# A pre-norm transformer layer on one core: when the second batch's statistics, the output weight's adapter and the first TensorE work are issued

## The chip, the cores and the metric

The kernel runs on 1 of the 8 cores of one Trainium2 chip. The metric is the device time of one execution in microseconds (us). Before the change three runs gave 944.48, 947.76 and 948.05 us, median 947.76. Engines are called TensorE (PE in the profile), VectorE (DVE), ScalarE (ACT), GpSimd (POOL) and SyncE (SP, here only a queue of DMAs).

## The reference

`x` is 4 batches of 512 tokens with 512 values, f32. Two residual parts follow each other:

```python
def lora_linear(x, W, b, Bm, Am):                 # rank 16
    out = jnp.einsum('bld,od->blo', x, W) + b
    upd = jnp.einsum('blr,or->blo', jnp.einsum('bld,rd->blr', x, Bm), Am)
    return out + 0.5 * upd

xn = layernorm(x)
q, k, v = (split16(lora_linear(xn, W, b, B, A)) for W, b, B, A in (q, k, v))   # 16 heads of 32
attn = softmax(einsum('bhqd,bhkd->bhqk', q, k) * 32 ** -0.5)
x = x + lora_linear(merge(attn @ v), Wo, bo, Bo, Ao)

h = silu(layernorm(x) @ w_gate) * (layernorm(x) @ w_up)    # 2048 wide
x = x + keep_2_largest_of_4(h) @ w_down
```

What is computed around the change: the layer norm of the second batch (mean, variance, scaling, transposition), and the output weight with its adapter folded in, `Wo' = Wo + 0.5 * (B^T A^T)`, which is first needed by the output projection of batch 0.

## The kernel before

**Precision.** Weights and activations are split into a high part (f32r) and a lower part, the rest of the subtraction, and each product is made of three: high x high, high x low, low x high (`three`, L384 to L387). ScalarE makes the high parts, VectorE or GpSimd the lower ones.

**Prologue (up to about 50 us).** ScalarE loads the adapters (`lora_raw`), makes their high part, and POOL the lower one (L768); TensorE waits for this (L573). Each weight then gets its adapter in four chunks `c`: TensorE multiplies the adapter's parts (`lora`, L488, three products with 16 rows and 512 columns), DVE adds the result times 0.5 to the raw weight (`add_lora`, L1080), ScalarE takes the high part (`weight_hi`) and POOL (L755) or DVE (`weight_lo`, L1087) the lower one. The order is q and k together, then v, then o; o's come at L601 (chunks 0 and 1) and L610 (chunks 2 and 3), with `add_lora(3, ...)` on DVE between the first reductions, `weight_hi(3, ...)` on ScalarE before the loop and `weight_lo(3)` on POOL before the loop. Beside this run the normalisation of batch 0 and the projections of the first groups.

**Attention loop.** `n` runs over 16 groups: 4 batches of 4 groups, each of 4 heads. A group has 16 units `u`: 4 key tiles times 4 heads. In each unit TensorE makes one score product (L508; the row maxima and a row of ones lie in the same stack, so that the maximum is subtracted by the product), ScalarE the exponential (L942), and POOL adds the probabilities of the key tiles (L801) for the sum. Every fourth unit TensorE multiplies the probabilities by v (`weigh`, L540), at u = 4 it makes the sums of the group before (L554). The rest of the unit slots is filled by hand, with the same tables read by all engines:
- `windows(n)`: four projections per group (12 products each) at u = 1, 2, 3 of each quarter. In group 0 they are q of group 2, v tile 2, k of group 2, v tile 3. All but the very first go through one bank, so each waits until its predecessor has been read: q and k by ScalarE (high part) and then DVE (`qk_lo`, L1066, which frees the bank), v by ScalarE alone.
- `max_units(n)`: the units at which TensorE makes the four 32-row products of the maxima (`maxima`, L522) into four banks, which DVE reduces (`reduce`, L1073). The next maxima wait for this reduction (`m_done`). At u = 11 the maxima are transposed, ScalarE copies them and stores them as a row into the stack by a DMA on its own queue (L860); the scores of the next group wait for it.
- batch 1's statistics: in group 0 (`BN0_AT`, `AGGR0_AT`) DVE makes four `bn_stats` at u = 2 and 3, the aggregates and the variance at u = 3, POOL the reciprocal deviation (`inverse_deviation(1)`) before the adds of key tile 2, DVE the four normalisations at u = 7, 10, 11 and 14. TensorE transposes the result in group 1 (`LN_FIRST_AT`, u = 8, 10, 12, 14), ScalarE and DVE split it. For the other batches this is done in the last group of a batch.
- the output projection of batch b - 1 and its residual, in later groups of batch b. The first one waits for `w_lo_done[3]`.

After the attention of all batches the gate, up and down projections run, which this change does not touch.

Each engine has one instruction order, so a wait stops whatever is written behind it. SP issues the stack's DMAs (twelve per group), the loads of x and the rest; none of its code is touched.

Of the kernel before, what the change touches and what calls it, by code (L numbers as in the profile page):

```python
# [5 lines left out]
P = 128  # L6
F32 = mybir.dt.float32
# [40 lines left out]
O_LO_AT = ({14: (1,)}, {}, {10: (2,), 14: (1,)}, {10: (1,)})  # L48
BN_AT, AGGR_AT = {2: (0,), 3: (1,), 14: (2, 3)}, 15
NORMALISE_AT = {3: 0, 5: 1, 10: 2, UNITS + 2: 3}  # L50
BN0_AT, AGGR0_AT, NORMALISE0_AT = {2: (0, 1), 3: (2, 3)}, 3, {7: (0,), 10: (1,), 11: (2,), 14: (3,)}
LN_AT = {3: (0, 1, 2), 7: (3,)}
LN_FIRST_AT = {8: 0, 10: 1, 12: 2, 14: 3}
DN_HI_AT = (2, 4, 5, 6)
UP_PART, GATE_PART = slice(1, 2), slice(0, 1)
GU_LO_AT = {UNITS * n + u: what for n, u, what in (
    (NG - 3, 6, (0, UP_PART)), (NG - 3, 10, (1, UP_PART)), (NG - 2, 2, (2, UP_PART)), (NG - 2, 5, (0, GATE_PART)),
    (NG - 2, 8, (3, UP_PART)), (NG - 2, 11, (1, GATE_PART)), (NG - 1, 1, (2, GATE_PART)), (NG - 1, 5, (3, GATE_PART)))}
LN1_PE_AT = {8: 0, 10: 1, 12: 2, 14: 3}


# [43 lines left out]


def max_units(n):
    return (0 if n else 2, 6, 9 if n % GROUPS == 1 else 8, 13 if n == 1 else 12)


def maxima_at(n, u):
# [5 lines left out]
def block_kernel(nc, x, wqkvo, lora, bias_cols, bo_rows, w_gu, w_down, out):  # L117
# [3 lines left out]
    with ExitStack() as ctx:  # L121
        def sb(name, at_kb, shape, dt=F32):
            return nc.alloc_sbuf_tensor_at(name, [P] + shape, dt, offset=start + int(at_kb * 1024))
# [19 lines left out]
        x_res = sb("x_res", 192, [2, D])  # L143
        lora_raw = sb("lora_raw", 192, [2, D])
        lora_lo = sb("lora_lo", 192, [2, D], F32R)
        lora_hi = sb("lora_hi", 168, [2, D], F32R)
        o_raw = sb("o_raw", 196, [2, L])
        recip = sb("recip", 200, [L])
        bo_sb = sb("bo_sb", 202, [D])
# [43 lines left out]
        ps_s, ps_m, ps_o, ps_pj = banks[0:2], banks[2:6], banks[6], (banks[7], banks[6])  # L193

        ps_maxT, ps_ln, ps_sum = ps_m[0], (ps_m[0], ps_m[1], ps_m[2], ps_m[1]), ps_m[3]
        ps_lora = [[banks[i] for i in of] for of in ((0, 2, 0, 2), (1, 3, 4, 5), (0, 1, 0, 1), (0, 1, 0, 1))]
        ps_ln0 = (banks[4], banks[5], banks[7], banks[6])
        ps_gate0, ps_ln1, ps_sum_last = banks[2:6], banks[7], banks[7]
        ps_o_tail = (banks[6], banks[7], banks[4], banks[5])
# [183 lines left out]
        def _(pe):  # L383
# [179 lines left out]
            def lora_vo(m, c):  # L563

                if c >= 2:
                    pe.wait_ge(lora_done[m], c - 1)
                elif m == 3:
                    pe.wait_ge(lora_done[2], c + 3)
                for term in range(3):
                    lora(m, c, term)  # L570


            pe.wait_ge(lora_lo_done, 1)  # L573
            for c in range(2):
# [23 lines left out]
                if c == 0:  # L598
                    maxima(0, 1)
            maxima(0, 2)  # L600
            for c in range(2):  # L601
                lora_vo(3, c)
            pe.wait_ge(w_lo_done[2], KT)
            for c in range(KT):
                project_v(("v", 0), c)
# [1 line left out]
            for c in range(KT):  # L607
                project_v(("v", 1), c)
            transpose_max(0)
            for c in range(2, KT):  # L610
                lora_vo(3, c)

            pe.wait_ge(lora_done[3], KT)
            maxima(1, 0)
            pe.wait_ge(consts_ready, 3 + RING)

            for n in range(NG):
                b, slot = divmod(n, GROUPS)
                for u in range(UNITS):
                    scores(n, u)  # L620
                    if u % GH == 0 and (n or u):
                        weigh(*((n, u // GH - 1) if u else (n - 1, KK - 1)))
                    if u == SUM_UNIT and n:

                        sums(n - 1)
                    if u in max_units(n):
                        ahead, t = maxima_at(n, u)
                        if ahead < NG:
                            if slot == 1 and b and u // GH in (1, 2):
                                pe.wait_ge(ln_done, TT * (b + 1) + 2 + u // GH)  # L630
                            if u // GH == 1 and n:
                                pe.wait_ge(sum_kept, n)
                            maxima(ahead, t)
                    if slot == 1 and b and u == 2 * GH + 1 or n == 2 and u == 0:
                        pe.wait_ge(ln_done, TT * (b + 2))
                    key = windows(n)[u // GH]
                    if key and u % GH in PROJECT_AT:
                        for c in PROJECT_AT[u % GH]:
                            project(key, c)
                    if n == 1 and u in LN_FIRST_AT:  # L640

                        t = LN_FIRST_AT[u]
                        wait_free(pe, ("k", 3))
                        if t:
                            pe.wait_ge(ln_done, TT + t)
                        transpose_x(1, t, ps_ln1)
                    if slot == 1 and b and u in LN_AT:

                        for t in LN_AT[u]:
                            if n + 1 < NG:  # L650
                                pe.wait_ge(m_done, TT * (n + 1) + 2 + u // GH)
                            transpose_x(b + 1, t, ps_ln[t])
                    if n == NG - 1 and u in LN1_PE_AT:
                        t = LN1_PE_AT[u]
                        wait_free(pe, ("up", J - 1))
                        if t:
                            pe.wait_ge(ln_done, TT * (BATCHES + 1) + t)
                        transpose_x(BATCHES + 1, t, ps_ln1)
                    if u == MAX_T_UNIT and n + 1 < NG:
                        transpose_max(n + 1)  # L660
# [78 lines left out]
        def _(pool):  # L739
# [40 lines left out]
                pool.wait_ge(consts_ready, 3 + i)  # L780
                nc.gpsimd.memset(stacks[i][STACK:STACK + 1, 1, :, :].bitcast(F32), 1.0).then_inc(consts_ready, 1)
            pool.wait_ge(consts_ready, 3 + RING)
            weight_lo(3)
            for n in range(NG):
                b, slot = divmod(n, GROUPS)
                if slot in (1, 2) and b:
                    for t in range(2 * slot - 2, 2 * slot):
                        add_bias(b - 1, t)
                for kt in range(1, KK):
                    if n == 0 and kt == 2:  # L790
                        inverse_deviation(1)
                    for j in range(GH):
                        pool.wait_ge(exp_done, UNITS * n + GH * kt + j + 1)
# [21 lines left out]
        def _(act):  # L815
# [92 lines left out]
            weight_hi(2, 3)  # L908
            k_hi(1)
            keep_v(0)  # L910
            weight_hi(3, 0)
            weight_hi(3, 1)
            keep_v(1)
            max_row(0)
            store_row(0)
            weight_hi(3, 2)
            weight_hi(3, 3)

            for n in range(NG):
                b, slot = divmod(n, GROUPS)  # L920
                for u in range(UNITS):
# [21 lines left out]
                        .then_inc(exp_done, 1)  # L943
                    if u == 1 and n:
                        keep_o(n - 1)
                    if u == MAX_T_UNIT + 1 and n + 1 < NG:
                        store_row(n + 1)
                    for back in O_HI_AT[slot].get(u, ()):
# [85 lines left out]
        def _(dve):  # L1034
# [48 lines left out]
            def weight_lo(m, c):  # L1083
# [3 lines left out]
                nc.vector.tensor_tensor(w_lo[m][:, c], w_raw[m][:, c], w_hi[m][:, c].bitcast(F32), ALU.subtract)\  # L1087
                    .then_inc(w_lo_done[m], 1)

            def keep_sum(n):  # L1090

                dve.wait_ge(sum_ready, n + 1)
                if n:
                    dve.wait_ge(o_norm, n)
                nc.vector.transpose(recip[:], (ps_sum_last if n == NG - 1 else ps_sum)[:]).then_inc(sum_kept, 1)
# [74 lines left out]
            qk_lo(("q", 1))  # L1170
            qk_lo(("k", 1))
            reduce(0, 2)
            add_lora(3, 0)
            add_lora(3, 1)
            reduce(0, 3)
            add_lora(3, 2)
            add_lora(3, 3)
            reduce(1, 0)

            for n in range(NG):  # L1180
                b, slot = divmod(n, GROUPS)
                for u in range(UNITS):
# [11 lines left out]
                    if slot == 1 and b and u == 4:  # L1194
                        for t in range(TT - 1):
                            ln_lo(b + 1, t, ps_ln[t])
                    if u == SUM_UNIT and n:
                        keep_sum(n - 1)
                    if u in max_units(n):
# [10 lines left out]
                    if n == 0 or slot == GROUPS - 1 and b < LAST:  # L1210
# [3 lines left out]
                            x_stats(layer, t, x_in[:, t, :])  # L1214
                        if u == (AGGR_AT if n else AGGR0_AT):
                            aggregate(layer)
                    if n == 0:
                        for t in NORMALISE0_AT.get(u, ()):
                            normalise(1, t)
                    if b and UNITS * slot + u in NORMALISE_AT:  # L1220
                        normalise(b + 1, NORMALISE_AT[UNITS * slot + u])
                    if UNITS * n + u in GU_LO_AT:
# [175 lines left out]
```

## Time and profile before

| | |
|---|---|
| median of three runs | 947.76 us |
| profiled execution | 949.43 us |
| its span (first to last instruction) | 947.5 us |
| mean granted TensorE clock | 0.993 |
| busy: TensorE, its weight loads, DVE, ACT, POOL | 923.3, 671.4, 614.8, 354.8, 313.1 us |

The span is what the profile's times refer to; the execution takes 1.9 us more. The granted clock is a share of 2.4 GHz; 0.5 is 1.2 GHz. In the rows a line like "L385 PE MATMUL" is one instruction or a run of equal ones (x4), with its start and duration; matmuls are pipelined, so a full-rate product of 512 columns lasts 0.39 us but the next one starts 0.23 us later. In brackets stands the idle time before it and what ended it.

### The profile page before, as it was taken

The page shows a single profiled execution, that of the slowest core. Times are in us where ns is not written, and L with a number is a line of the kernel's source. Part 1 is how long each engine was busy: PE and PEld are TensorE (multiplying, and loading weights), DVE is VectorE, ACT ScalarE, POOL GpSimd, SP SyncE. Part 2 cuts the span into 40 slices and gives each one's busy share as a digit, 9 for nine tenths or more (in the row PEclk, how much of TensorE's full clock was granted, in tenths as well). Part 3 has the DMA queues.
Part 4 walks back from the last instruction along what each step waited for, and adds up shares of the span by engine and source line. Part 5 has one row for each costly group of instructions (what it writes and reads, how often), then busy time and mean ns, then how long its engine had stood idle before and what let it go on. Part 6 is the DMA issues. An engine that isn't in the chain of part 4 may idle for free.

```text
span 947.5 us, 11963 instructions
## 1 busy us (share of the span) xinstructions
PE 923.3 (97%) x4416; PEld 671.4 (71%) x4416; DVE 614.8 (65%) x757; ACT 354.8 (37%) x577; POOL 313.1 (33%) x241
## 2 busy tenths in 40 slices
PE   4989899999999999999999999999999999999998
PEld 3655455655665566567888888888888888888886
DVE  6765777677767777877767555644765365557437
ACT  3335555555555555663322312213212213122120
POOL 4446777787778777882100000000000000000000
PEclk9979999999999999999999999999999999999999
DMA  6522423352336236701302101002010002010012
GB/s 255 115 64 67 112 68 90 89 157 68 90 90 156 68 90 178 223 4 42 111 1 71 64 1 44 1 1 78 12 45 1 0 24 66 1 45 23 23 44 89
DMA packets 27304, 65.66 MB, mean 69 GB/s; under 512 B 4720, under 2 KB 4976, under 8 KB 25456
## 3 DMA queue, kind: packets, MB, share of 16 engines
q1 hardware_dynamic: 26592, 64.25, 24.1%
q8 instruction: 36, 0.59, 0.3%
q10 hardware_dynamic: 656, 0.66, 0.2%
q14 instruction: 20, 0.16, 0.1%
HBM read 32.25 MB, written 7.34 MB: 42 GB/s over the span
## 4 chain that ended last, share of the span: by engine, by line
PE 93%; DVE 5%; ACT 1%; DMA 1%; issue 0%; POOL 0%; DVEq 0%; POOLq 0%
PE bank L385 16%; PE bank L386 15%; PE bank L387 15%; PE max_banks L385 9%; PE max_banks L386 9%; PE max_banks L387 9%; PE bank L508 7%; PE bank L540 6%; PE max_banks L522 3%; DVE neg_max L1073 2%; PE max_banks L554 1%; PE bank L488 1%; PE bank L496 1%; PE max_banks L496 1%; DMA lora_raw<-lora_in 1%
## 5 line engine op out<-in xcount | busy, mean ns | idle before, releaser
L942 ACT ACTIVATE probs<-bank 128x512 f32<-128x512 f32 x256 | 152.2, 596 | 115.0 <-PE bank L508 114.6
L801 POOL TENSOR_TENSOR p_sum<-p_sum,probs 128x512 f32<-128x512 f32 x128 | 175.0, 1392 | 13.8 <-ACT probs L942 12.7
L1073 DVE TENSOR_REDUCE neg_max<-max_banks 128x4 f32<-128x2048 f32 x64 | 146.6, 2291 | 34.7 <-PE max_banks L522 34.0
L801 POOL TENSOR_TENSOR p_sum<-probs 128x512 f32<-128x512 f32 x64 | 84.3, 1347 | 82.3 <-PE max_banks L554 72.0
L508 PE MATMUL bank<-stack 97*128 97x512 f32 x256 | 110.6, 433 | 0.1
L1251 DVE TENSOR_TENSOR h<-max_banks,silu 128x512 f32<-128x512 f32 x30 | 20.7, 691 | 92.4 <-PE max_banks L387 92.3
L818 ACT ACTIVATE hT_hi<-h 128x2048 fp32r<-128x2048 f32 x15 | 28.8, 1917 | 133.7 <-PE bank L387 85.1
L385 PE MATMUL bank<-xn2T_hi,gu_hi 128*128 128x512 f32 x192 | 74.8, 390 | 0.0
L385 PE MATMUL max_banks<-xn2T_hi,gu_hi 128*128 128x512 f32 x192 | 74.8, 390 | 0.0
L387 PE MATMUL max_banks<-xn2T_hi,gu_lo 128*128 128x512 f32 x192 | 74.7, 389 | 0.0
L387 PE MATMUL bank<-xn2T_hi,gu_lo 128*128 128x512 f32 x192 | 74.7, 389 | 0.0
L386 PE MATMUL bank<-xn2T_lo,gu_hi 128*128 128x512 f32 x192 | 74.7, 389 | 0.0
L386 PE MATMUL max_banks<-xn2T_lo,gu_hi 128*128 128x512 f32 x192 | 74.7, 389 | 0.0
L508 PEld LDWEIGHTS bank<-stack 97*128 97x128 f32 x256 | 48.4, 190 | 37.1 <-issue 14.0
L540 PE MATMUL bank<-probs,v_sb 128*32 128x512 f32 x512 | 68.2, 604 | 1.2 <-ACT probs L942 0.7
L974 ACT ACTIVATE silu<-max_banks 128x512 f32<-128x512 f32 x34 | 20.2, 597 | 122.4 <-PE max_banks L387 122.4
L1251 DVE TENSOR_TENSOR h<-bank,silu 128x512 f32<-128x512 f32 x30 | 20.6, 688 | 65.4 <-PE bank L387 65.3
L982 ACT ACTIVATE h_abs<-h 128x512 f32<-128x512 f32 x64 | 39.8, 626 | 42.5 <-DVE h L1251 42.5
L1297 DVE TENSOR_TENSOR hT_lo<-h,hT_hi 128x2048 fp32r<-128x2048 f32 x15 | 34.4, 2292 | 31.7 <-ACT hT_hi L818 31.7
L385 PE MATMUL max_banks<-dn_hi,hT_hi 128*128 128x512 f32 x120 | 47.1, 392 | 0.0
L387 PE MATMUL max_banks<-dn_hi,hT_lo 128*128 128x512 f32 x120 | 46.7, 390 | 0.0
L386 PE MATMUL max_banks<-dn_lo,hT_hi 128*128 128x512 f32 x120 | 46.7, 389 | 0.0
(173 smaller groups left out, 1955.3 us busy)
## 6 DMA issues: line engine op xcount, KB each, us to landing
stack<-qk_parts SPq DMA_DIRECT2D x192, 128.0 KB, 2.4
gu_raw<-w_gu_in SPq DMA_DIRECT2D x16, 512.0 KB, 3.6
x_in<-x_in SPq DMA_DIRECT2D x8, 512.0 KB, 5.3
x_res<-x_in SPq DMA_DIRECT2D x16, 256.0 KB, 3.0
dn_raw<-w_down_in SPq DMA_DIRECT2D x4, 1024.0 KB, 4.9
x_dram<-x_res SPq DMA_DIRECT2D x12, 256.0 KB, 2.4
x_in<-x_dram SPq DMA_DIRECT2D x6, 512.0 KB, 8.6
y<-x_dram SPq DMA_DIRECT2D x3, 1024.0 KB, 7.5
```

The lines of the kernel that those rows point to most:

```text
L385: nc.tensor.matmul(dst, a_hi, b_hi, start=first, stop=False)
L386: nc.tensor.matmul(dst, a_hi, b_lo, start=False, stop=False)
L387: return nc.tensor.matmul(dst, a_lo, b_hi, start=False, stop=last)
L508: nc.tensor.matmul(ps_s[u % 2][:], held[0:STACK + 1, 1, j, kt * P:(kt + 1) * P], held[0:STACK + 1, 0, j, :], start=True, stop=True).then_i ...
L540: mm = nc.tensor.matmul(ps_o[j * HD:(j + 1) * HD, :], v_sb[:, kt, head * HD:(head + 1) * HD], probs[:, kt % 2, j, :], start=kt == 0, stop= ...
L801: nc.gpsimd.tensor_tensor(p_sum[:, j, :], a, probs[:, kt % 2, j, :], ALU.add)\
L818: return nc.scalar.activation(dst, src, ACT.Copy)
L942: nc.scalar.activation(probs[:, kt % 2, j, :], ps_s[u % 2][:], ACT.Exp, scale=SCALE)\
L982: nc.scalar.activation(h_abs[:, j, :], h[:, j, :], ACT.Abs).then_inc(abs_done, 1)
L1073: nc.vector.tensor_reduce(neg_max[:, n % 2, t:UNITS:TT], max_banks[:], AX.X, ALU.max, negate=True)\
L1251: nc.vector.tensor_tensor(h[:, j, :], src, silu[:, j % 2, :], ALU.mult).then_inc(h_ready, 1)
L1297: nc.vector.tensor_tensor(hT_lo[:], h[:], hT_hi[:].bitcast(F32), ALU.subtract).then_inc(hT_lo_done, 1)
```

## The change

- TensorE multiplies the identity by itself 16 times (128x128, f32, into bank 6) before it waits for the adapters.
- Batch 1's statistics go from u = 2, 3 of group 0 to u = 9, 10 (aggregates at 11), the reciprocal deviation one key tile later on POOL, the normalisations to u = 1, 3, 5, 7 of group 1.
- The output weight's adapter goes from the prologue into group 1: products at u = 3 and u = 15 into two of the maxima's banks, adds on DVE one unit later, high parts on ScalarE at u = 5, 6 of group 1 and u = 2, 3 of group 2, lower parts on DVE instead of POOL at u = 3, 5, 7, 11 of group 2. The adapters' high part moves from the place of `p_sum` to that of `oT_hi`.
- The first maxima of group 2 go from u = 0 to u = 2 and, like those of group 1 behind u = 3, wait for the adds.

```diff
-BN0_AT, AGGR0_AT, NORMALISE0_AT = {2: (0, 1), 3: (2, 3)}, 3, {7: (0,), 10: (1,), 11: (2,), 14: (3,)}
+BN0_AT, AGGR0_AT, NORMALISE0_AT = {9: (0, 1), 10: (2, 3)}, 11, {1: 0, 3: 1, 5: 2, 7: 3}
+O_WEIGHT_LO_AT = (3, 5, 7, 11)
+LORA_O_UNIT = 3
+LORA_O_AT = {LORA_O_UNIT: (0, 1), 15: (2, 3)}
+WARM_UP = 16
 def max_units(n):
-    return (0 if n else 2, 6, 9 if n % GROUPS == 1 else 8, 13 if n == 1 else 12)
+    return (2 if n in (0, 2) else 0, 6, 9 if n % GROUPS == 1 else 8, 13 if n == 1 else 12)
-        lora_hi = sb("lora_hi", 168, [2, D], F32R)
+        lora_hi = sb("lora_hi", 152, [2, D], F32R)
-        ps_lora = [... ((0, 2, 0, 2), (1, 3, 4, 5), (0, 1, 0, 1), (0, 1, 0, 1))]
+        ps_lora = [... ((0, 2, 0, 2), (1, 3, 4, 5), (0, 1, 0, 1), (3, 4, 3, 4))]
 TensorE, lora_vo
-                elif m == 3:
-                    pe.wait_ge(lora_done[2], c + 3)
 TensorE, prologue
+            pe.wait_ge(consts_ready, 3)
+            for _ in range(WARM_UP):
+                nc.tensor.matmul(banks[6][:, 0:P], ident[:], ident[:], start=True, stop=True)
             pe.wait_ge(lora_lo_done, 1)
...
             maxima(0, 2)
-            for c in range(2):
-                lora_vo(3, c)
...
             transpose_max(0)
-            for c in range(2, KT):
-                lora_vo(3, c)
-            pe.wait_ge(lora_done[3], KT)
             maxima(1, 0)
+            pe.wait_ge(lora_done[2], KT)
 TensorE, loop
+                            if n == 2 or n == 1 and u > LORA_O_UNIT:
+                                pe.wait_ge(lora_done[3], 2 * n)
                             maxima(ahead, t)
...
+                    if n == 1 and u in LORA_O_AT:
+                        pe.wait_ge(m_done, TT * 2 + 2 if u < UNITS // 2 else TT * 3 + 1)
+                        for c in LORA_O_AT[u]:
+                            lora_vo(3, c)
 POOL
-            weight_lo(3)
-                    if n == 0 and kt == 2:
+                    if n == 0 and kt == KK - 1:
                         inverse_deviation(1)
 ScalarE: weight_hi(3, 0 .. 3) out of the prologue
+                    if n == 1 and u in (5, 6):
+                        weight_hi(3, u - 5)
+                    if n == 2 and u in (2, 3):
+                        weight_hi(3, u)
 DVE: add_lora(3, 0 .. 3) out of the prologue
+            def weight_o_lo(c):
+                dve.wait_ge(w_hi_done[3], c + 1)
+                nc.vector.tensor_tensor(w_lo[3][:, c], w_raw[3][:, c], w_hi[3][:, c].bitcast(F32), ALU.subtract)\
+                    .then_inc(w_lo_done[3], 1)
+                    if UNITS * n + u - 1 - UNITS in LORA_O_AT:
+                        for c in LORA_O_AT[UNITS * n + u - 1 - UNITS]:
+                            add_lora(3, c)
+                    if n == 2 and u in O_WEIGHT_LO_AT:
+                        weight_o_lo(O_WEIGHT_LO_AT.index(u))
...
-                    if n == 0:
-                        for t in NORMALISE0_AT.get(u, ()):
-                            normalise(1, t)
+                    if n == 1 and u in NORMALISE0_AT:
+                        normalise(1, NORMALISE0_AT[u])
```

## Rows read from the trace of the kernel before

**Rows 1.** The page, busy time of each engine

```profile
PE 923.3 (97%) x4416; PEld 671.4 (71%) x4416; DVE 614.8 (65%) x757; ACT 354.8 (37%) x577; POOL 313.1 (33%) x241
```

**Rows 2.** Windows: from:to, length, busy PE, PEld, DVE, ACT, POOL, clock, DMA

```profile
47.00:50.40 3.40, 2.62 (x15) 1.36 (x13) 1.38 (x2) 1.84 (x4) 1.37 (x2) 1.00 0.93 184
50.40:53.80 3.40, 3.40 (x14) 1.99 (x10) 2.29 (x1) 1.80 (x4) 2.05 (x2) 0.52 0.72 282
...
60.60:64.00 3.40, 3.04 (x9) 1.76 (x10) 0.49 (x2) 0.60 (x1) 0.26 (x1) 0.52 0.00 0
...
80.60:103.50 22.90, 19.87 (x121) 10.62 (x117) 14.93 (x14) 13.17 (x24) 14.49 (x12) 1.00 0.28 63
```

**Rows 3.** Timeline, the first work of PE

```profile
10.68 0.63 PE L488 MATMUL bank<-lora_hi,lora_lo 16*128 16x512 f32 x2
...
12.52 1.97 PE L496 MATMUL max_banks<-ident,x_in 128*128 128x128 f32 x8
```

**Rows 4.** Chain of waits in group 0: start, us, what

```profile
56.29 2.39 DVE stats L1036 x4
...
60.25 0.66 DVE qk_parts L1066
```

**Rows 5.** Timeline of PE in group 0, the probs products and the wait between

```profile
56.60 1.06 PE L540 MATMUL bank<-probs,v_sb 128*32 128x512 f32 x8
...
60.96 0.79 PE L385 MATMUL bank<-w_hi_v,xnT_hi 128*128 128x512 f32 x1 [2.85 <-DVE qk_parts L1066]
...
68.20 1.06 PE L540 MATMUL bank<-probs,v_sb 128*32 128x512 f32 x8
...
73.66 1.06 PE L540 MATMUL bank<-probs,v_sb 128*32 128x512 f32 x8
```

**Rows 6.** Timeline, group 0, u = 8 to 13: maxima, their reduction, the product of u = 13

```profile
69.20 0.50 PE L522 MATMUL max_banks<-qk_parts 32*128 32x512 f32 x4
...
69.76 2.29 DVE L1073 TENSOR_REDUCE neg_max<-max_banks 128x4 f32<-128x2048 f32 x1 [0.46 <-PE max_banks L522]
...
75.43 0.40 PE L385 MATMUL bank<-w_hi_v,xnT_hi 128*128 128x512 f32 x1
```

**Rows 7.** Timeline, batch 0's normalisations, and group 2, u = 6 to 9

```profile
11.21 2.14 DVE L1052 TENSOR_SCALAR x_in<-x_in,mv,rstd 128x512 f32<-128x512 f32 x4
...
111.66 2.29 DVE L1073 TENSOR_REDUCE neg_max<-max_banks 128x4 f32<-128x2048 f32 x1 [1.06 <-PE max_banks L522]
...
116.30 0.50 PE L385 MATMUL bank<-xnT_hi,w_hi_q 128*128 128x512 f32 x1
```

**Rows 8.** Timeline of PE, the output adapter's first product and what follows its six

```profile
39.58 0.39 PE L488 MATMUL bank<-lora_hi 16*128 16x512 f32 x1
...
41.04 0.50 PE L385 MATMUL bank<-w_hi_v,xnT_hi 128*128 128x512 f32 x1
```

**Rows 9.** Timeline, the end of the prologue

```profile
48.28 0.60 ACTq L860 DMA_DIRECT2D stack<-row_max  x1
...
49.95 0.50 PE L522 MATMUL max_banks<-qk_parts 32*128 32x512 f32 x4 [0.78 <-DVE w_raw_o L1080]
```

**Rows 10.** DMA issues up to 140 us: KB each, median us to landing

```profile
stack<-row_max ACTq DMA_DIRECT2D x4, 8.0 KB, 1.9
```

**Rows 11.** The tile w_raw_o: duration ns min/median/max, first and last start

```profile
L1080 DVE SCALAR_TENSOR_TENSOR w_raw_o<-bank,w_raw_o x4: 682/687/692, 42.7 to 49.2; 128x512 f32<-128x512 f32 x4
L818 ACT ACTIVATE w_hi_o<-w_raw_o x4: 623/626/630, 44.6 to 49.9; 128x512 fp32r<-128x512 f32 x4
```

**Rows 12.** Timeline, the change from group 1 to group 2

```profile
100.34 2.28 DVE L1073 TENSOR_REDUCE neg_max<-max_banks 128x4 f32<-128x2048 f32 x1
...
102.33 1.06 PE L540 MATMUL bank<-probs,v_sb 128*32 128x512 f32 x8 [0.70 <-ACT probs L942]
```

**Rows 13.** Lines L1087 and L1113: duration ns min/median/max, first and last start

```profile
L1087 DVE TENSOR_TENSOR w_lo_k<-w_raw_k,w_hi_k x2: 683/688/692, 24.2 to 24.8; 128x512 fp32r<-128x512 f32 x2
...
L1113 DVE SCALAR_TENSOR_TENSOR oT_lo<-o_raw,bias,oT_hi x16: 741/1426/1832, 118.4 to 437.7; 128x512 fp32r<-128x512 f32 x16
```

More of the change, by code:

```diff
@@ L195, in block_kernel @@
         ps_maxT, ps_ln, ps_sum = ps_m[0], (ps_m[0], ps_m[1], ps_m[2], ps_m[1]), ps_m[3]
-        ps_lora = [[banks[i] for i in of] for of in ((0, 2, 0, 2), (1, 3, 4, 5), (0, 1, 0, 1), (0, 1, 0, 1))]
+        ps_lora = [[banks[i] for i in of] for of in ((0, 2, 0, 2), (1, 3, 4, 5), (0, 1, 0, 1), (3, 4, 3, 4))]
         ps_ln0 = (banks[4], banks[5], banks[7], banks[6])
@@ L910, in _ @@
             keep_v(0)
-            weight_hi(3, 0)
-            weight_hi(3, 1)
             keep_v(1)
@@ L915, in _ @@
             store_row(0)
-            weight_hi(3, 2)
-            weight_hi(3, 3)
             for n in range(NG):
@@ L1172, in _ @@
             reduce(0, 2)
-            add_lora(3, 0)
-            add_lora(3, 1)
             reduce(0, 3)
-            add_lora(3, 2)
-            add_lora(3, 3)
             reduce(1, 0)
```

## The prediction

> **What bounds the kernel now.** I read the page's busy time first: TensorE is busy for 97% of the span [rows 1], so over most of it only a cut in its work or a rise of its clock would count. The edits, however, all lie in the first 125 us. There I read the windows for stretches where it is not busy or its granted clock is near half, then the chain of waits, then the timeline around each moved instruction.
>
> The windows show two stretches at 0.52 of full clock (1.2 GHz instead of 2.4): 50.4 to 53.8, behind one in which TensorE was busy 2.62 of 3.40 us, some 1.4 us of it with adapter products of 16 rows, and 60.6 to 64.0 [rows 2]. They show 1.00 before 23 us as well, yet adapter products there last 0.63 us each [rows 3], at full clock 0.39 [rows 8]; I go by durations there. The chain names the cause of the second stretch: DVE does four bn_stats of batch 1, the aggregates and the variance from 56.29 to 60.25, and only then frees group 2's query bank [rows 4]. TensorE waits 2.85 us for it and goes on at 60.96 [rows 5]. What follows in group 0 is nearly back to back.
>
> **The sum, part by part** (minus is a gain).
>
> *Statistics out of u = 2, 3 of group 0.* The units 4 to 7 took 11.60 us from one probs product to the next (56.60 to 68.20). The units 8 to 11, with the same 12 projection products and one set of maxima, took 5.46 (68.20 to 73.66) [rows 5]. What is above that, 6.14 us, is 2.85 of wait and 3.29 of low clock. Without the statistics DVE frees the bank right after ScalarE's copy, at about 57.9, when TensorE ends its scores anyway. I take all of it: -6.1. If only the wait goes and the low clock stays, -2.85.
>
> *The same statistics at u = 9 to 11.* They now sit between the reduction of u = 8 and the freeing of group 2's key bank, which TensorE needs at u = 13. From those maxima to that product it has 6.23 us (69.20 to 75.43) [rows 6]. DVE needs 0.56 to the start of the reduction, 2.29 for it, 3.96 for statistics, aggregates and variance and 0.70 to free the bank [rows 4, 6]: 7.51. A new wait of 1.3 us: +1.3. Were it hidden it would be 0; were the reduction of u = 12 to come late too, 2.3.
>
> *Batch 1's four normalisations, into group 1, u = 1 to 7*: 0.54 us each (four take 2.14) and in DVE's gaps ahead of u = 8; at 111.66 it waits 1.06 us for TensorE in the same place of group 2 [rows 7]. rstd, one kt later on POOL, is ready units before. Zero, and 0.5 if one gap were gone. They write x_in, whose next load waits for its transposes as now.
>
> *Output adapter out of the prologue.* Six products of 0.23 us each stand between 39.58 and 41.04 [rows 8], so what is behind comes 1.4 earlier; the later six and their adds kept the maxima of group 1 waiting until 49.95. But the first scores wait for the row of maxima too: issued on ScalarE's queue at 48.28 [rows 9], and such a row lands after 1.9 us [rows 10], at 50.2, against scores right behind those maxima, at 50.4. The row moves by the first six products alone, less 0.1 for a reduction that then ends last. I take -1.3. The bounds are 0 (another transfer ahead of it) and -2.8 (both six). TensorE idles for some 2 us there instead of running adapter products, so I leave the low clock of 50.4 to 53.8 as it is. No DMA is moved; SP's issues follow the banks that they wait for.
>
> *Six products at u = 3 of group 1.* TensorE is back to back there; 6 x 0.23 and the switches seen around them [rows 8] make +1.5. DVE's two adds (0.69 each) and ScalarE's two copies (0.63) [rows 11] lie in idle time; 0 for them, 0.7 if a bank is freed behind one.
>
> *Six products at u = 15 of group 1.* They wait for the reduction of the maxima issued at u = 13, which ends at 102.62; TensorE, idle for 0.70 us, would go on with probs products at 102.33 [rows 12]. Adapter products from 102.7 to 104.2 and one score product put those at 104.4: 2.1 later. Queued behind this wait are the scores of group 2, whose exps ScalarE then has later by as much. The maxima of u = 0 go to u = 2 and are work either way. +2.1, between 1.5 (no wait) and 2.4.
>
> *Lower parts of the output weight from POOL to DVE* (group 2, u = 3, 5, 7, 11). POOL's four held nobody (its sums wait for the first exps): 0. On DVE one takes 0.69 where POOL is not in its way [rows 13]. Those of u = 3, 5 and 11 meet 0.5 to 1 us of idle time. That of u = 7 enters a row without a gap: reduction at 111.66, reciprocal, transposition, scaling, key bank freed at 116.25, TensorE's next product at 116.30 [rows 7]. +0.7; bounds 0 and 3.0 (two that take 1.83 and are not hidden, 2.3 above my value).
>
> What a row shows of POOL's side: the two-input DVE operation on oT takes 0.741 us at best, 1.426 in the median and 1.832 at worst [rows 13], with POOL adding in many of the same places. The Trainium skill, page "SBUF — State Buffer", section "SBUF: two separate sides", has GpSimd and those DVE operations that have two SBUF inputs take an exclusive pair of ports in turns, the loser blocked for the whole instruction. The spread of the oT row agrees; by it the term would be up to 3.0.
>
> *Sixteen products of identity*, while the adapters load. TensorE has no work before 9.66, and the constants that they wait for are among POOL's first instructions. Eight transposes of 128x128 took 1.97 us at low clock [rows 3], so 16 take at least 4. Four probs products of 512 columns took 1.06 at full clock [rows 5], 2.1 at low; one of 128 columns is at most a quarter of that, 16 of them 8.5. I take 7, over before 9.66. If the clock is then up, the first adapter products and transposes end some 2 us earlier, but DVE normalises until 13.35 [rows 7] before it adds the adapter, and ScalarE and POOL split the weights behind it: this chain, not TensorE, sets the first projection. -0.2; bounds -1 and +1 (the products outlast 9.66).
>
> **Sum**: -6.1 + 1.3 - 1.3 + 1.5 + 2.1 + 0.7 - 0.2 = -2.0 us. The profiled execution took 949.4 us around its span of 947.5, 1.7 above the median 947.76 of three runs that reach from 944.48 to 948.05. Against it that is 947.4, against the median **945.8 us**. A measurement here can tell 0.5%, 4.7 us, from no change.
>
> **Rivals.**
> A, clearly faster, 942.8: the clock stays up where group 0 starts as well, and the wait at u = 13 is hidden. Half clock over the 3.4 us from 50.4 costs 1.7 [rows 2]; 2.0 + 1.7 + 1.3 = 5.0 below. For it: the 16-row products that stood ahead of that stretch are gone. Against: TensorE still waits for the row, and 7.51 us on DVE stand against 6.23. Chance 0.24.
>
> B, slower than before, 949.2: the clock falls at the end of group 1. There a wait for the reduction (1.1 us) and six 16-row products (1.5) now stand next to each other, much like 47.0 to 50.4, behind which the clock was 0.52 [rows 2]. Two low stretches of 3.4 us, as the 3.29 lost behind 57.2 to 60.6 amount to, cost 3.4: -2.0 + 3.4 = +1.4. It decides from 2 us lost to the clock on; one stretch gives 947.5. Against it: 80.6 to 103.5, busy 19.87 of 22.90, stays at 1.00. Chance 0.14.
>
> C, 948.1: DVE's lower parts wait for POOL, which runs its first four adds of the group at u = 5 to 7. Each of those two then takes up to 1.83 instead of 0.69 and both reach the key bank: 2.3 on top, +0.3. The skill's port rule above says so. Chance 0.12.
>
> D, the identity products do nothing for the clock: TensorE is idle between them and 9.66, and low again. Then 946.0, the forecast but for 0.2; it is part of the forecast's case.
>
> **Numbers.** Forecast 0.50, A 0.24, B 0.14, C 0.12. Faster by over 0.5% (below 943.0): half of A and a fourth of the forecast's own spread, 0.24. Slower by over 0.5% (above 952.5) takes B with a further wait: 0.04. Within: 0.72. Range: three of the bounds going one way reach 3 to 4 us from the forecast; with most of A and all of B, 941.0 to 949.8.
>
> **What would show it.** Right: no TensorE wait near 58 us and clock 1.00 behind it; a wait of about 1.3 us for qk_parts at u = 13 of group 0; first scores near 49; adapter products behind a reduction at the end of group 1, 12 of them inside the group, and the group longer by some 3.5 us. Wrong: a low clock still around 60; w_lo_o on DVE over 1.5 us with TensorE behind it; a low stretch near 100; identity products beyond 9.6; or the first projection over 1 us earlier, which would say that the first clock did matter.

## The result and the profile after

The changed kernel takes 953.04 us (median of 12 runs, 949.36 to 954.89), the one before 947.96 (12 runs, 944.48 to 949.53). The ratio is 1.0053, interval 1.0038 to 1.0069: 5.0 us slower, where 2.0 us faster was forecast and 949.8 was the upper end of the range. The profiled execution has a span of 952.6 us, against 947.5.

The page of the changed kernel, busy time of each engine, to be read against [rows 1]:

```profile
PE 934.6 (98%) x4448; PEld 679.9 (71%) x4448; DVE 617.8 (65%) x761; ACT 354.9 (37%) x577; POOL 308.7 (32%) x237
```

TensorE has 32 instructions more. They are the 16 identity products, two instructions each, and take 6.4 us in a stretch where it was idle. So its busy time does not tell the loss; the stretches do. First its timeline in group 0, for [rows 5, 6, 9]:

```profile
48.50 1.19 PE L512 MATMUL bank<-stack 97*128 97x512 f32 x2 [1.98 <-DMA stack<-row_max]
...
56.03 1.06 PE L544 MATMUL bank<-probs,v_sb 128*32 128x512 f32 x8
...
61.72 1.06 PE L544 MATMUL bank<-probs,v_sb 128*32 128x512 f32 x8
...
69.28 0.50 PE L389 MATMUL bank<-w_hi_v,xnT_hi 128*128 128x512 f32 x1 [0.18 <-DVE qk_parts L1074]
...
73.56 1.06 PE L544 MATMUL bank<-probs,v_sb 128*32 128x512 f32 x8 [0.55 <-ACT v_sb L826]
```

The first scores come at 48.50 instead of 50.39, behind a wait of 1.98 for the row of maxima. Units 4 to 7 take 5.69 us instead of 11.60, and the new wait at u = 13 is 0.18. Group 1 starts 6.05 us earlier than before (73.56 against 79.61). By the start of group 3 this lead has become a loss of 5.2 (130.58 against 125.42 for the probs products): groups 1 and 2 cost 11.2 us more than before, and the whole difference of the two spans (5.1) stands there. Windows over them, with [rows 2]'s columns:

```profile
90.00:100.00 10.00, 6.72 (x38) 3.48 (x36) 8.34 (x9) 6.05 (x12) 8.41 (x7) 0.96 0.14 29
100.00:110.00 10.00, 10.00 (x38) 5.13 (x40) 4.47 (x5) 4.43 (x8) 0.73 (x1) 0.70 0.88 234
110.00:120.00 10.00, 7.92 (x49) 3.84 (x41) 9.12 (x10) 4.83 (x9) 8.29 (x6) 0.98 0.01 2
120.00:130.00 10.00, 9.88 (x42) 6.95 (x43) 7.23 (x7) 4.80 (x9) 6.94 (x6) 0.85 0.00 1
```

Two clock losses, around 100 to 110 and behind 120. What stands ahead of each shows in the timeline (TensorE at the end of group 1, answering to [rows 12]; then POOL, DVE and TensorE in group 2, u = 5 to 9, answering to [rows 7]):

```profile
98.97 0.65 PE L492 MATMUL max_banks<-lora_hi 16*128 16x512 f32 x1 [1.29 <-DVE neg_max L1081]
99.42 0.62 PE L492 MATMUL max_banks<-lora_lo,lora_hi 16*128 16x512 f32 x1
...
102.40 1.94 PE L544 MATMUL bank<-probs,v_sb 128*32 128x512 f32 x8
...
111.70 5.47 POOL L809 TENSOR_TENSOR p_sum<-probs 128x512 f32<-128x512 f32 x4 [10.97 <-PE max_banks L558]
...
112.23 1.30 DVE L1100 TENSOR_TENSOR w_lo_o<-w_raw_o,w_hi_o 128x512 fp32r<-128x512 f32 x1
113.46 2.28 DVE L1081 TENSOR_REDUCE neg_max<-max_banks 128x4 f32<-128x2048 f32 x1
...
116.57 1.16 DVE L1100 TENSOR_TENSOR w_lo_o<-w_raw_o,w_hi_o 128x512 fp32r<-128x512 f32 x1
...
117.13 3.40 POOL L809 TENSOR_TENSOR p_sum<-p_sum,probs 128x512 f32<-128x512 f32 x2
117.65 1.75 DVE L1121 TENSOR_TENSOR o_raw<-o_raw,recip 128x512 f32<-128x512 f32 x1
...
119.33 0.74 DVE L1074 SCALAR_TENSOR_TENSOR qk_parts<-bank,bias,qk_parts 128x512 fp32r<-128x512 f32 x1
...
120.12 0.80 PE L389 MATMUL bank<-xnT_hi,w_hi_q 128*128 128x512 f32 x1 [2.20 <-DVE qk_parts L1074]
```

At the end of group 1 TensorE waits 1.29 us for the reduction, then six adapter products last about 0.62 each, which is half clock (at full clock 0.39 [rows 8]). The probs products behind them run at half clock too (1.94 instead of 1.06). In group 2 DVE's lower parts take 1.30 and 1.16 us instead of 0.69, the scaling of o_raw behind them 1.75, and the key bank comes 2.20 us late; the product behind is at half clock again.

Group by group, from one probs product to the next, before and after: group 1 22.7 and 28.8 us (79.61 to 102.33, 73.56 to 102.40), group 2 23.1 and 28.2 (to 125.42 and 130.58).

### The profile page after: what moved, and what is told of

Same layout as the page of the kernel before. It is cut to its first block, busy times and chain, and to the rows that moved or that the text cites. A ratio compares the mean times of both kernels' runs of the same rounds, so it can differ in the third digit from the quotient of the medians.

```text
span 952.6 us, 12031 instructions
## 1 busy us (share of the span) xinstructions
PE 934.6 (98%) x4448; PEld 679.9 (71%) x4448; DVE 617.8 (65%) x761; ACT 354.9 (37%) x577; POOL 308.7 (32%) x237
## 4 chain that ended last, share of the span: by engine, by line
PE 92%; DVE 6%; DMA 1%; issue 1%; ACT 0%; POOL 0%; DVEq 0%
PE bank L389 15%; PE bank L390 15%; PE bank L391 14%; PE max_banks L389 9%; PE max_banks L390 9%; PE max_banks L391 9%; PE bank L512 7%; PE bank L544 6%; PE max_banks L526 2%; DVE neg_max L1081 2%; PE max_banks L558 1%; PE bank L500 1%; PE max_banks L500 1%; DMA x_in<-x_in 1%; DVE stats L1044 1%
## 5 line engine op out<-in xcount | busy, mean ns | idle before, releaser
L826 ACT ACTIVATE hT_hi<-h 128x2048 fp32r<-128x2048 f32 x15 | 28.8, 1917 | 133.4 <-PE bank L391 85.1
```

The lines of the kernel that those rows point to most:

```text
L826: return nc.scalar.activation(dst, src, ACT.Copy)
```

## The experiments

All but e6 were timed beside the kernel before. Ratios are against that kernel, with their 95% intervals; 0.1% is 0.95 us. Differences between two experiments are taken from these ratios and are uncertain by 1.7 to 2 us either way.

**Parts alone.** e1: the statistics alone (the first lines of the diff, the normalisations and `inverse_deviation` on the kernel before).

> The kernel before with batch 1's statistics at u = 9 to 11 of group 0 and the normalisations in group 1; no identity products, the output adapter in the prologue. Theory 1 (the whole loss is the adapter's move, the statistics alone are a gain): the wait at 58 us and the low clock behind it go, a wait of about 1 us at u = 13 comes, 4 to 5 us faster than before, 943.5. Theory 2 (the late statistics and normalisations crowd DVE in group 1 and give back what they save): within 1 us of before.

Measured: 944.05 us, 0.9962 (0.9949 to 0.9975), 3.6 us faster. Theory 1 holds, at the lower end of its size.

e2: the adapter alone.

```diff
 changed kernel
-WARM_UP = 16
+WARM_UP = 0
-BN0_AT, AGGR0_AT, NORMALISE0_AT = {9: (0, 1), 10: (2, 3)}, 11, {1: 0, 3: 1, 5: 2, 7: 3}
+BN0_AT, AGGR0_AT, NORMALISE0_AT = {2: (0, 1), 3: (2, 3)}, 3, {7: (0,), 10: (1,), 11: (2,), 14: (3,)}
```

> The changed kernel with the statistics and normalisations where they were and without identity products: only the output adapter and its splits are moved. Theory 1: 8 to 11 us slower than before (956 to 959), group 1 and group 2 longer by 5 to 6 us each. Theory 2: 4 to 6 us slower, the rest of the loss coming from the statistics.

Measured: 954.7, 1.0078 (1.0057 to 1.0098), 7.4 us slower: just below theory 1's span and above theory 2's. With e1's gain this leaves nothing of the loss to the statistics.

e3: the identity products alone, put into the kernel before.

> The kernel before with the 16 identity products alone. Theory 1: no change, within 1 us, since DVE sets the first projection and the clock is low again in front of it. Rival: the products hold the clock in its low state longer or leave it in another place (in the changed kernel it stayed low until 24 us): 1 to 2 us slower. Other rival: a gain of 1 to 2 us from a first projection at full clock.

Measured: 946.0, 0.9996 (0.9979 to 1.0014): no change within 1.8 us. e8 takes them out of the changed kernel (`WARM_UP = 0`):

> The changed kernel without the 16 identity products. Theory 1 (they do nothing for the time; e3 was level with before): within 1 us of the changed kernel, 952 to 954. Rival (the sum of e1, e2 and e3 is 1.5 us less than the whole change, because the products leave the clock in a worse place together with the rest): 951.5 or less.

Measured: 954.14, 1.0067 (1.0046 to 1.0087), against the changed kernel's 1.0053: no difference that these intervals show, and none in the direction of the rival. e1, e2 and e3 add up to 3.4 us, the whole to 5.0; the intervals of the four leave room for that.

The timeline of e3 shows more than its time does. DVE, then TensorE, in group 0:

```profile
54.33 2.46 DVE L1040 BATCH_NORM_STATS2 stats<-x_in 128x6 f32<-128x512 f32 x4
56.83 0.38 DVE L1049 BATCH_NORM_AGGREGATE mv<-stats 128x2 f32<-128x6 f32 x4
57.24 0.17 DVE L1052 TENSOR_SCALAR var_eps<-mv 128x4 f32<-128x4 f32 x1
57.40 0.75 DVE L1070 SCALAR_TENSOR_TENSOR qk_parts<-bank,bias,qk_parts 128x512 fp32r<-128x512 f32 x1
```
```profile
56.01 0.63 PE L387 MATMUL bank<-xnT_hi,w_lo_q 128*128 128x512 f32 x1
...
58.21 0.51 PE L385 MATMUL bank<-w_hi_v,xnT_hi 128*128 128x512 f32 x1
```

The statistics stand at u = 2, 3 as before, yet there is no wait: here the projection of q ran at half clock (0.63 us a product) until the bank was due, and the statistics were over by then. Behind it the clock is full. So the 2.85 us wait and the low clock behind it [rows 2, 5] are one arrangement of that stretch; this execution has another, and reaches group 1 at 74.58 instead of 79.61 with the same statistics (1.7 of these 5.0 us stand already at the third maxima, 37.56 against 39.23). It was luck which of them the prediction saw: the profiled execution of the kernel before, 949.43, is among its slowest (944.48 to 949.53), that of e3, 944.42, among e3's fastest (944.11 to 949.59). The variance takes 0.17 here and 1.13 in the kernel before, where POOL was adding at that moment (chain and timeline of the kernel before):

```profile
59.12 1.13 DVE var_eps L1048
```
```profile
57.73 2.49 POOL L801 TENSOR_TENSOR p_sum<-probs 128x512 f32<-128x512 f32 x2 [5.28 <-ACT probs L942]
```

POOL's two adds end at 60.22, the variance at 60.25.

**The lower parts.** e4 puts them on POOL, where it waits for the sums:

```diff
 DVE
-                    if n == 2 and u in O_WEIGHT_LO_AT:
-                        weight_o_lo(O_WEIGHT_LO_AT.index(u))
 POOL
             for n in range(NG):
+                if n in (2, 3):
+                    weight_lo(3, range(2 * n - 4, 2 * n - 2))
```

> The changed kernel with the four lower parts of the output weight on POOL, two at the start of group 2 and two at that of group 3, where POOL waits 5 us for the sums anyway, instead of on DVE. Theory 1: the 2.20 us wait of TensorE for the key bank in group 2 goes and with it the low clock behind it (some 1.5 us): 3 to 4 us faster than the changed kernel, 949.5. Rival (the clock of group 2 is low from what happens at the end of group 1 and DVE is full in any case): under 1.5 us faster.

Measured: 950.74, 1.0025 (1.0011 to 1.0038), 2.7 us less than the changed kernel: between the two, nearer to theory 1. Its DVE timeline, for the rows at 116.57 to 119.33 above:

```profile
115.48 0.71 DVE L1117 STREAM_TRANSPOSE recip<-recip_col 128x512 f32<-128x512 f32 x1
116.23 0.69 DVE L1123 TENSOR_TENSOR o_raw<-o_raw,recip 128x512 f32<-128x512 f32 x1
116.84 0.74 DVE L1076 SCALAR_TENSOR_TENSOR qk_parts<-bank,bias,qk_parts 128x512 fp32r<-128x512 f32 x1
```

The row has no gap and no wait in it, the scaling takes 0.69, and TensorE shows no wait in this place. The scaling ends as POOL's next add begins (116.77); in the changed kernel it starts at 117.65, behind POOL's adds of 117.13. Is it the engine or the place? e11 leaves the lower parts on DVE and moves only the places:

```diff
-                    if n == 2 and u in O_WEIGHT_LO_AT:
-                        weight_o_lo(O_WEIGHT_LO_AT.index(u))
+                    for c in {(2, 1): (0,), (2, 2): (1,), (3, 3): (2, 3)}.get((n, u), ()):
+                        weight_o_lo(c)
```

> The changed kernel with the four lower parts still on DVE, but where POOL waits for the sums: u = 1 and 2 of group 2 and u = 3 of group 3. Theory 1 (they cost much because they take turns with POOL's adds, in a row of DVE work that has no gap): each takes 0.69 us, the scaling of o_raw behind them 0.7 to 0.9 instead of 1.75, the 2.20 us wait of TensorE goes; level with e4, 2 to 3 us faster than the changed kernel. Rival (0.69 us four times more on DVE is itself the cost): at least half of the loss against e4 stays.

Measured: 949.75, 1.0027 (1.0013 to 1.0042), level with e4. The tile w_lo_o, first in the changed kernel, then in e11 (ns, min/median/max):

```profile
L1100 DVE TENSOR_TENSOR w_lo_o<-w_raw_o,w_hi_o x4: 681/920/1305, 109.2 to 122.8; 128x512 fp32r<-128x512 f32 x4
```
```profile
L1100 DVE TENSOR_TENSOR w_lo_o<-w_raw_o,w_hi_o x4: 677/682/684, 101.4 to 133.2; 128x512 fp32r<-128x512 f32 x4
```

Away from POOL's adds all four take 0.68, and the scaling 0.69. The place costs the 2.7 us, not the engine. The place means two things here, the collision with POOL and a row of DVE work without a gap; e11 takes away both at once. The durations show the collision's part: 0.61 and 0.47 us more for the two subtractions and 1.06 for the scaling, 2.1 in all. This is what the Trainium skill, page "SBUF — State Buffer", section "SBUF: two separate sides", says of DVE operations with two SBUF inputs beside GpSimd: they take turns. The trace agrees, with 1.30 and 1.16 us instead of 0.68. What the prediction left out is that the neighbour pays too: the scaling has two SBUF inputs as well, and was pushed into POOL's adds.

**The second six products.** e5 is e4 with them at u = 3 of group 2, where their reduction is long over, the maxima of group 2 back at u = 0, and the high parts of their two chunks at u = 5, 6 (the diff shows the first two):

```diff
-LORA_O_AT = {LORA_O_UNIT: (0, 1), 15: (2, 3)}
+LORA_O_AT = {UNITS + LORA_O_UNIT: (0, 1), 2 * UNITS + LORA_O_UNIT: (2, 3)}
-    return (2 if n in (0, 2) else 0, ...
+    return (0 if n else 2, ...
-                        pe.wait_ge(m_done, TT * 2 + 2 if u < UNITS // 2 else TT * 3 + 1)
+                        pe.wait_ge(m_done, TT * (n + 1) + 2)
```

> As e4 (lower parts on POOL), and the second six adapter products at u = 3 of group 2 instead of u = 15 of group 1, so that the reduction they need is over; the maxima of group 2 are back at u = 0. Theory 1 (the second six products cost more than their own 1.4 us because they wait 1.3 us behind a reduction and because this wait beside 16-row products takes the clock down): about 3 us faster than e4, level with before (947 to 948), no stretch near half clock at the end of group 1. Rival (the 16-row products take the clock down by themselves): only 1.3 us faster than e4, with a low stretch behind each six.

Measured: 946.27, 0.9987 (0.9974 to 1.0000), 3.6 us less than e4. With the statistics' gain of 3.6 in it, e5 is about level with before; the 12 products, inside the groups, cost no more than that gain once they wait for nothing at u = 15. In its profile the granted clock is 1.00 from 73 to 123 us. The size is theory 1's. Its cause I then tried to split. e12 keeps the wait and moves the products:

```diff
 e5
+                    if n == 1 and u == 15:
+                        pe.wait_ge(m_done, TT * 3 + 1)
```

> As e5 (second six adapter products at u = 3 of group 2, lower parts on POOL), but with TensorE's wait for the reduction at u = 15 of group 1 kept, without products behind it. e4 has both there, e5 neither; e4 against e5 is 3.6 us. Theory 1 (wait and 16-row products together take the clock down): the wait alone costs 0.5 to 1.5 us over e5, 947 to 948, and the clock is 1.00 behind it. Rival (the wait alone does it, the products' rows do not matter): 3 us or more over e5, 949.5, with a low stretch behind.

Measured: 949.24, 1.0017 (1.0000 to 1.0034). That is 2.8 us above e5, with an interval of about 2 either way, and 0.8 below e4, which these runs don't tell from e4. Theory 1 had 0.5 to 1.5 over e5, the low edge of the interval; the rival's 3 fits better: the wait alone seems to make most of the difference. Its direct part is small: a 1.26 us wait replaces 0.70 us that TensorE idled there anyway. Nor does this profile show the rest as a low stretch behind the wait; the low stretch lies ahead of it:

```profile
90.00:95.00 5.00, 3.70 (x20) 1.52 (x20) 4.36 (x5) 3.42 (x7) 3.85 (x4) 0.65 0.00 2
95.00:100.00 5.00, 4.43 (x23) 2.20 (x15) 2.25 (x2) 2.29 (x5) 2.87 (x3) 0.66 0.01 2
100.00:105.00 5.00, 4.31 (x24) 2.54 (x25) 4.22 (x4) 2.59 (x6) 4.97 (x4) 1.00 0.93 274
```

e9 goes the other way and fills the wait of the changed kernel with work:

```diff
+                        if u == 15:
+                            pe.wait_ge(exp_done, UNITS * n + u)
+                            for _ in range(5):
+                                nc.tensor.matmul(ps_s[0][:], w_hi[2][:, 0, 0:P], w_hi[2][:, 1, :],
+                                                 start=True, stop=True)
```

> The changed kernel with five unused products of 128 rows (1.2 us at full clock) in TensorE's 1.29 us wait at u = 15 of group 1, in front of the six adapter products. Theory 1 (idle time and 16-row products next to each other take the clock down there): the products and what follows run at full clock, 1.5 to 3 us faster than the changed kernel, 950 to 951.5, though TensorE has more to do. Rival (the low stretch comes from elsewhere in group 1, or the clock falls behind the 16-row products anyway): no gain, 953 or more.

Measured: 950.74, 1.0032 (1.0018 to 1.0046), 2.0 us less than the changed kernel, though TensorE has five products more. Its timeline:

```profile
97.87 2.15 PE L649 MATMUL bank<-w_hi_v 128*128 128x512 f32 x5
99.95 0.49 PE L492 MATMUL max_banks<-lora_hi 16*128 16x512 f32 x1
100.29 0.39 PE L492 MATMUL max_banks<-lora_lo,lora_hi 16*128 16x512 f32 x1
```

The fillers begin at half clock (five in 2.15 us), and the adapter products are at full clock. Here too the clock was low from 90 on. So the second half of group 1, where TensorE idles 3 us in small pieces even before the change, is low in some executions and not in others.

The profiles, one execution of each kernel, show two low stretches side by side. One stands at the products of u = 15: in all five kernels that have the wait and the six products there (the changed one, e2, e8, e4, e11) the probs products behind them take 1.85 to 1.94 us. Where one of the two is missing (the wait filled in e9, the products gone in e12, both gone in e5) they take 1.06 or 1.07. That speaks for wait and products together. The other begins near 90, between u = 8 and 12, in e4, e9, e11 and e12; up to there their code is that of the changed kernel and e5, whose profiles don't show it, so nothing at u = 15 can be its cause. It is also where e12's profile has its low clock, and it leaves unexplained why e12 is slower than e5 over 12 runs. So it is shown that six products placed behind the reduction at u = 15 cost 3.6 us more than at u = 3 of group 2 (e4 against e5). How much of it is the wait, how much the 16 rows, stays open.

**The rows.** e6, timed once, adds unused products to groups in which TensorE has no gap.

```diff
+                rows, count = PROBES.get((n, u), (0, 0))       # {(6, 2): (16, 12), (10, 2): (128, 12),
+                for _ in range(count):                         #  (7, 2): (16, 24), (11, 2): (128, 24)}
+                    nc.tensor.matmul(ps_s[u % 2][:], w_hi[0][0:rows, 0, 0:P], w_hi[0][0:rows, 1, :],
+                                     start=True, stop=True)
```

> The kernel before with products added that nothing uses, at u = 2 of four groups in which TensorE has no gap: 12 with 16 rows in group 6 and 24 in group 7, 12 with 128 rows in group 10 and 24 in group 11, all of 512 columns into the bank of that unit's scores. Theory 1a (16-row products take as long as 128-row ones but do little to hold the clock): both kinds take 0.23 us each, and only behind the 16-row ones, surely behind the 24, does the clock fall. Theory 1b (only idle time takes it down): granted clock 1.00 throughout, groups longer by 2.8 and 5.5 us whatever the rows.

The four runs of products in order of time, then windows inside the 24 of 16 rows and the 24 of 128:

```profile
196.66 3.03 PE L510 MATMUL bank<-w_hi_q 16*128 16x512 f32 x12
...
222.58 8.28 PE L510 MATMUL bank<-w_hi_q 16*128 16x512 f32 x24
...
303.09 2.88 PE L510 MATMUL bank<-w_hi_q 128*128 128x512 f32 x12
...
328.58 5.60 PE L510 MATMUL bank<-w_hi_q 128*128 128x512 f32 x24
```
```profile
226.00:230.00 4.00, 4.00 (x11) 3.08 (x10) 0.00 (x0) 0.00 (x0) 0.00 (x0) 0.50 0.33 76
...
330.00:334.00 4.00, 4.00 (x19) 3.32 (x18) 1.17 (x2) 0.00 (x0) 0.00 (x0) 1.00 0.89 204
```

Twelve take about the same time with either number of rows (3.03 and 2.88). Of the 24, those with 128 rows take 5.60 us at full clock; those with 16 rows take 8.28, and the clock falls to half while TensorE is busy without a gap. Theory 1a holds for 24, in one execution and at one place for each kind; the 12 (the adapter has 6 at a time) did not take it down by themselves.

**Better kernels.** e7 is e1 with the adapter in the prologue where TensorE waits for the row: `transpose_max(0)`, chunks 0 to 2 into banks 0, 1 and 7, `maxima(1, 0)`, chunk 3 into bank 6.

> e1 (late statistics, no identity products) with the output adapter's 12 products still in the prologue but behind the transposed maxima: three chunks ahead of group 1's first maxima, the fourth behind them, where TensorE waits for the row of maxima in the changed kernel. Theory 1 (in the prologue the adapter costs only what it puts in front of the row): the first scores come 1.0 to 1.4 us earlier than in e1, 943 against 944, faster than both kernels. Rival: the adds delay the reduction of group 1's first maxima and give it back: level with e1.

Measured: 945.2, 0.9967 (0.9952 to 0.9982): level with e1, which is the rival's time. The scores came at 48.41 against 50.26, but 1.1 us of that stand already at the third maxima (37.45 against 38.56), ahead of the edit; the edit's own part is 0.7. From 52 to 56 us the granted clock is 0.50 in this execution of e7 and 1.00 in that of e1, which would take such a gain back; whether it does so in most executions isn't shown.

e10 is e1 with unused 128-row products in two waits of the prologue, three ahead of `maxima(1, 0)` and two behind it.

> e1 (late statistics, no identity products) with three unused 128-row products in TensorE's 0.78 us wait for the last adapter adds and two in the wait for the row of maxima (0.50 us). Theory 1: the clock falls less often where group 0 starts, 0.5 to 1.5 us faster than e1's 944 in the median, faster than both kernels. Rival (the twelve adapter products with 16 rows there take it down in any case): level with e1.

Measured: 943.91, 0.9963 (0.9949 to 0.9978): level with e1. e1, e7 and e10 are all 3.1 to 3.6 us faster than the kernel before, and so faster than both; e1 is the simplest.

## Why the prediction was wrong, step by step

The ledger of the measured parts, in us: statistics -3.6 (e1); lower parts where they stand, +2.7 (changed kernel less e4); the second six where they stand, +3.6 (e4 less e5); the rest, +2.4 (e5 less e1: 12 products inside the groups instead of the prologue, and the identity products). They are steps from one kernel to the next, so they add up to the measured +5.0, to rounding, by themselves; the second and third are clear of their uncertainty of 2.0 and 1.8. The forecast was 2.0 faster, the result 5.0 slower. Of the 7 us between them, 3.0 belong to the second six products (0.6 forecast beyond their own 1.5 of work, 3.6 measured), 2.0 to the lower parts, 1.2 to the statistics and 0.9 to the rest (about 1.5 forecast).

- *Statistics, -6.1 + 1.3 = -4.8.* Measured -3.6: right in mechanism, too large in size, and both terms were off. The -6.1 was read from one execution in which wait and low clock both stood; e3's profile shows the same code without the wait. The +1.3 became 0.18 us, mostly because 1 us of the variance's 1.13 was a wait for POOL, which u = 11 doesn't have (0.17).
- *Normalisations, 0.* Mis-sized: units 8 to 11 of group 1 took 6.66 instead of 6.11. The fourth normalisation took 1.62 us beside POOL's adds, not the 0.54 read from batch 0's four, and delays the key bank (TensorE waits 0.88 for it instead of 0.34). e1's profile has the same (1.62, and 0.84), so this loss is part of its -3.6. The rows of POOL and DVE in the changed kernel:

```profile
82.78 5.21 POOL L809 TENSOR_TENSOR p_sum<-probs 128x512 f32<-128x512 f32 x4 [8.13 <-PE max_banks L558]
...
86.64 1.62 DVE L1060 TENSOR_SCALAR x_in<-x_in,mv,rstd 128x512 f32<-128x512 f32 x1
```

- *Prologue, -1.3.* The direction was right, and the scores do wait for the row's DMA; the size was half of what was forecast. The first scores came 1.9 earlier, but 1.3 of that stood already at the third maxima, ahead of the first product that was moved (first line from the kernel before, second from the changed one):

```profile
39.23 0.51 PE L522 MATMUL max_banks<-qk_parts 32*128 32x512 f32 x4 [0.20 <-DVE neg_max L1073]
```
```profile
37.96 0.50 PE L526 MATMUL max_banks<-qk_parts 32*128 32x512 f32 x4 [0.20 <-DVE neg_max L1081]
```

From there to the scores it is 11.16 us before (39.23 to 50.39) and 10.54 after (37.96 to 48.50); e8, whose maxima stand at 39.24, has its scores at 49.83. The move is worth 0.6. The row was issued at 45.90 and the scores began 2.6 behind it, where the prediction had counted 1.9. And this execution lost most of the lead again: from 48 to 52 us the clock is 0.50, and the first probs products of group 0 come at 56.03, only 0.6 ahead of before (56.60).

- *u = 3 of group 1, +1.5.* The quarter took 7.11 instead of 5.33: +1.8. Right.
- *u = 15 of group 1, +2.1.* **The step that failed first.** From u = 12 to group 2 it took 8.70 instead of 4.91, +3.8, and the next quarter 7.20 instead of 5.56. The wait was there (1.29), but the products ran at half clock. The prediction priced the stretch at full clock and put the clock into rival B alone. By e4 against e5 this place costs 3.6 us beyond the products' own time; why the clock falls there is open in part, as said above.
- *Lower parts on DVE, +0.7.* **The step that failed second.** +2.7 by e4, under the bound of 3.0. That bound came from the oT row, 1.83 for one operation; the sum took 0.69, the row without POOL, although POOL's adds do run there. In the trace the two subtractions took 1.30 and 1.16, not 1.83, and the rest came from what the bound too had left out, the scaling behind them at 1.75. So the size near the bound is in part luck.
- *Identity products, -0.2.* Within what the intervals tell from nothing (e3, e8). They end at 7.96, and the first projection comes at 18.19 instead of 18.53, as the chain through DVE said; in this execution it then ran at half clock until 24.
- *Rivals.* B and C were each given as the forecast plus one mishap, 0.14 and 0.12. Both came at once. With their prices and the statistics' gain 1.2 smaller, the prediction's own sum is -2.0 + 3.4 + 2.3 + 1.2 = +4.9, outside its range and where the result lies. It lies so close by some luck: the statistics' gain is put in as measured, and the prologue gave 0.6 instead of 1.3. The rivals are no alternatives: e4 takes C away and leaves B, so both can hold at once, and that case needed a price and a chance of its own.

## What to carry to other kernels

A step of another engine moved into a loop that has no gap has to be priced with the work that runs beside it there: the same DVE subtraction was 0.68 us alone, up to 1.30 beside POOL's adds, and pushed its neighbour into them, which made that 1 us longer. Put it where the other engine waits (e4, e11), and put products where what they wait for is already over (e5 against e4: 3.6 us). A low-clock stretch behind a wait in one profile is not a term to subtract in full; look whether the wait and the stretch are two faces of one arrangement.

## What the runs showed of the hardware

TensorE's granted clock fell to half in a stretch in which it was busy throughout: 24 products in a row with 16 rows each took 8.28 us, 24 with 128 rows 5.60 (e6). So a busy TensorE alone didn't keep the clock up here. The Trainium skill, page "TensorE: Matmul & The Clock Gate", section "Part 1: The HAM clock gate", has it that the half rate is the default and activity releases it; in e6, behind products of 16 rows without a gap, the clock stood at that half rate (0.50 from 226 to 230 us).

Two kinds of DVE work took longer beside POOL's adds: the subtraction and the scaling with two SBUF inputs (0.68 and 0.69 us alone; up to 1.30 and 1.75), and operations with one such tensor, the normalisation (0.54; 1.62 in e1 and the changed kernel) and the variance of 128x4 (0.17; 1.13).
